# Layer 2's long product moved two groups on, its pairs turned by component; layer 0's destination records filled by ScalarE

### What is the reference?

```python
h = jnp.maximum(_layernorm(x, axis=-1), 0.0)
x = x + _L2_gnn_ref(h, edge_index, edge_attr_4, node_vec1, ...)
# inside, for layers 0 and 2: a0, a1 = scalars and vectors of the aggregated messages
u0 = einsum('nu,nv,uvw->nw', xs, a0, Wu_ss) + einsum('nui,nvi,uvw->nw', xv, a1, Wu_vv)
u1 = einsum('nu,nvi,uvw->nwi', xs, a1, Wu_sv) + einsum('nui,nv,uvw->nwi', xv, a0, Wu_vs)
```

### Which lines change?

In layer 0 ScalarE copies key, place and address into the staged records of 44 destination chunks, and GpSimd only waits for that and scatters. In layer 2 `multiply` and `sum_up` 5 stand in group 3 and not 1, the update in group 4 and not 2, and ScalarE's normalisation behind its copy of the turned tile. In both layers the products of pairs are turned component by component, and VectorE's `multiply` 0, 1 and 2 wait for one component each; `sum_up` 0 and 1 stand one place earlier; and VectorE reads the mixed own rows from PSUM, without ScalarE's copy.

```diff
@@ -465,10 +467,10 @@
             sp.wait_ge(filled_dram, 32)
             load_outer(0)
 
-            def load_attributes(k, s, at):
+            def load_attributes(k, s, at, done=chunk_loaded):
                 stage, wide, attrs = (stage_s, REC_S, a["attrs_4"]) if k == 0 else (stage_d, REC_D, a["attrs"])
                 sp.dma_start(stage[:, s, :, 2:wide].rearrange("p (q c) r -> p q c r", q=4),
-                             attrs.rearrange("p (q c) r -> p q c r", q=4)[:, :, bass.ds(at * 4, 4), :]).then_inc(chunk_loaded[s], 16)
+                             attrs.rearrange("p (q c) r -> p q c r", q=4)[:, :, bass.ds(at * 4, 4), :]).then_inc(done[s], 16)
 
             def chunk(i, first, last):
                 for s in range(1 if last else 2):
@@ -526,7 +528,7 @@
                         more(i, c)
                         if c < 2:
                             sp.wait_ge(chunk_scattered[c], i * (CHUNK * 16) + (SCATTERED[c] + CHUNK * 16))
-                            load_attributes(1, c, i * 2 + (2 + c))
+                            load_attributes(1, c, i * 2 + (2 + c), late_loaded)
 
                 def records(i):
                     for c in range(SLOTS):
@@ -565,20 +567,22 @@
             pool.affine_select(out=upto_b[:, :], in_=ones[:, :], compare_op=ALU.is_ge, fill=0.0, base=0,
                                pattern=[[-1, P]], channel_multiplier=1).then_inc(consts_ready, 1)
 
-            def scatter_chunk(k, s, c, early):
+            def scatter_chunk(k, s, c, early, filled=False):
                 stage = (stage_s, stage_d)[k]
                 slots = (slots_src, slots_dst)[k]
-                pool.wait_ge(chunk_loaded[s], 16)
-                pool.sem_clear(chunk_loaded[s])
-                if early:
-
-                    pool.wait_ge(addr_ready, c + 1)
-                    pool.tensor_tensor(seen[:, :], ones[:, 0:1], ones[:, 0:1], ALU.mult)
-                pool.tensor_copy(stage[:, s, :, 0].bitcast(I32).rearrange("p (q c) -> p q c", q=4), chunk_cols(key[1 - k], c))
-                pool.tensor_copy(stage[:, s, :, 1].rearrange("p (q c) -> p q c", q=4), chunk_cols(loc[k], c))
-                pool.tensor_copy(to[:, s, :].bitcast(I32).rearrange("p (q c) -> p q c", q=4), chunk_cols(addr[k], c)).then_inc(chunk_filled[s], 1)
-                pool.wait_ge(chunk_filled[s], 1)
-                pool.sem_clear(chunk_filled[s])
+                if not filled:
+                    pool.wait_ge(chunk_loaded[s], 16)
+                    pool.sem_clear(chunk_loaded[s])
+                    if early:
+
+                        pool.wait_ge(addr_ready, c + 1)
+                        pool.tensor_tensor(seen[:, :], ones[:, 0:1], ones[:, 0:1], ALU.mult)
+                    pool.tensor_copy(stage[:, s, :, 0].bitcast(I32).rearrange("p (q c) -> p q c", q=4), chunk_cols(key[1 - k], c))
+                    pool.tensor_copy(stage[:, s, :, 1].rearrange("p (q c) -> p q c", q=4), chunk_cols(loc[k], c))
+                    pool.tensor_copy(to[:, s, :].bitcast(I32).rearrange("p (q c) -> p q c", q=4), chunk_cols(addr[k], c)).then_inc(chunk_filled[s], 1)
+                done = late_filled if filled else chunk_filled
+                pool.wait_ge(done[s], 1)
+                pool.sem_clear(done[s])
                 for j in range(CHUNK):
                     pool.indirect_dma_start(out=slots, out_offset=bass.IndirectOffsetOnAxis(ap=to[:, s, j:j + 1], axis=0),
                                             in_=stage[:, s, j, :], in_offset=None).then_inc(chunk_scattered[s], 16)
@@ -622,7 +626,7 @@
                         for g in range(TURN):
                             gather(g, False)
                             if g in (2, 6):
-                                scatter_chunk(1, g // 4, i * 2 + (EARLY + g // 4), False)
+                                scatter_chunk(1, g // 4, i * 2 + (EARLY + g // 4), False, True)
                     with pool.Fori(NTILES - LATE_TURNS, NTILES) as i:
                         for g in range(TURN):
                             gather(g, False)
@@ -740,8 +744,18 @@
                 if layer == 2:
                     scale_outer(1)
 
+                def fill_chunk(s, c):
+
+                    act.wait_ge(late_loaded[s], 16)
+                    act.sem_clear(late_loaded[s])
+                    copy(stage_d[:, s, :, 0].bitcast(I32).rearrange("p (q c) -> p q c", q=4), chunk_cols(key[0], c))
+                    copy(stage_d[:, s, :, 1].rearrange("p (q c) -> p q c", q=4), chunk_cols(loc[1], c))
+                    copy(to[:, s, :].bitcast(I32).rearrange("p (q c) -> p q c", q=4), chunk_cols(addr[1], c)).then_inc(late_filled[s], 1)
+
                 if pairwise:
-                    def turn(i, edges, cur, prev):
+                    def turn(i, edges, cur, prev, fills=False):
+                        if fills:
+                            fill_chunk(0, i * 2 + EARLY)
                         if cur and prev:
                             old, tile = node_tiles(i - 2, 2)
                         elif cur:
@@ -753,7 +767,7 @@
                             spread_low(i)
                             empty(i)
                             spread_high(i)
-                        if prev:
+                        if prev and (layer == 0 or not cur):
                             norm_root(i, 2)
                             norm_rows(i, 2, old)
                         if cur:
@@ -761,11 +775,12 @@
                             act.wait_ge(n_mixed, i + ranks)
                             wait_for(act, b_used, i * 6 + (6 * half - 6))
                             copy(b_agg[0:NT, :], o[:, 0:F])
-                            copy(fin[0:NT, 0:F], o[:, F:2 * F])
                             copy(b_st[0:NT, 0:S], st_h[0:NT, 0:S])
                             for c in (1, 2):
                                 copy(b_st[0:NT, c * S:c * S + S], o[:, 0:S])
                             copy(b_h[0:NT, :], st_h[0:NT, :]).then_inc(b_staged, 1)
+                        if fills:
+                            fill_chunk(1, i * 2 + (EARLY + 1))
                         if prev and layer == 0:
                             act.wait_ge(p_turned, i - 1)
                             copy(p_t[:, 0:NT], bank(4, 0, NT))
@@ -773,6 +788,9 @@
                         if cur:
                             act.wait_ge(b_turned, i + half)
                             copy(b_t, bank(6, 0, 2 * NT)).then_inc(b_copied, 1)
+                        if prev and cur and layer == 2:
+                            norm_root(i, 2)
+                            norm_rows(i, 2, old)
                         if prev and layer == 0:
 
                             act.wait_ge(table_written, i * 16 + (TABLES[0] - 32))
@@ -781,11 +799,22 @@
                             act.wait_ge(p_done, i - 1)
                             act.dma_start(rows_of(table[1], old), proj[0:NT, :]).then_inc(table_written, 16)
                         if cur:
-                            act.wait_ge(b_pairs_turned, i + half)
+                            act.wait_ge(b_pairs_turned, i * 3 + 3 * half)
                             copy(pairs_t[:, 0:4 * NT], bank(6, 0, 4 * NT))
                             copy(pairs_t[:, 4 * NT:], bank(7, 0, 4 * NT)).then_inc(b_pairs_copied, 1)
 
-                    layer_turns(act, turn)
+                    if layer == 0:
+
+                        turn(0, True, False, False, True)
+                        turn(1, True, True, False, True)
+                        with act.Fori(2, NTILES - LATE_TURNS) as i:
+                            turn(i, True, True, True, True)
+                        with act.Fori(NTILES - LATE_TURNS, NTILES) as i:
+                            turn(i, True, True, True)
+                        turn(NTILES, False, True, True)
+                        turn(NTILES + 1, False, False, True)
+                    else:
+                        layer_turns(act, turn)
                 elif layer == 1:
                     def stage_wide(third, k, n):
 
@@ -990,12 +1019,12 @@
                 def turn_pairs(i):
 
                     pe.wait_ge(b_pairs, i + half)
-                    for c in range(8):
-                        for m in range(3):
+                    for m in range(3):
+                        for c in range(8):
                             at = m * V * V + c * P
                             last = mm(bank(6 + c // 4, (c % 4) * NT, (c % 4) * NT + NT), prod[0:NT, at:at + P], ident[0:NT, 0:NT],
-                                      start=(m == 0), stop=(m == 2), skip_group_check=True)
-                    last.then_inc(b_pairs_turned, 1)
+                                      start=(m == 0 and c % 4 == 0), stop=(m == 2), skip_group_check=True)
+                        last.then_inc(b_pairs_turned, 1)
 
                 def pairs_out(i):
                     pe.wait_ge(b_pairs_copied, i + half)
@@ -1342,7 +1371,7 @@
                     def pairs(i):
 
                         dve.wait_ge(b_staged, i + half)
```

(17 more changed lines are left out.)

### Where does the old version spend its time?

One profiled execution on the slowest core, in us unless ns is written; L12 is line 12 of the kernel. 1 busy time (PEld: TensorE's weight loads), 2 busy tenths in 40 slices (PEclk: granted clock), 3 DMA queues, 4 the chain that ended last, 5 costly groups with the idle time before them and its releaser, 6 DMA issues.

```text
span 7989.4 us, 100502 instructions
## 1 busy us (share of the span) xinstructions
PE 4958.0 (62%) x26618; PEld 3150.2 (39%) x26618; DVE 4905.9 (61%) x10772; ACT 1031.9 (13%) x3078; POOL 5232.5 (65%) x5570
## 2 busy tenths in 40 slices
PE   6447440255555455566888888676777766666665
PEld 1001000233334333344555555455555544444444
DVE  8999992155545455566777777467777776444443
ACT  0000000000110001011333333211111111001100
POOL 0778776777777777756666666465555553777775
PEclk9555555566666666678999999677777776555655
DMA  6000001222222222243333333522222224333335
GB/s 203 4 4 2 4 4 19 57 58 60 61 62 59 58 63 60 61 53 67 80 78 81 79 78 78 56 56 49 49 51 50 51 50 43 94 94 93 94 94 62
DMA packets 522656, 483.22 MB, mean 60 GB/s; under 512 B 350752, under 2 KB 429918, under 8 KB 520670
## 3 DMA queue, kind: packets, MB, share of 16 engines
q0 software_dynamic: 225280, 329.68, 20.4%
q1 hardware_dynamic: 284310, 144.74, 7.4%
q10 hardware_dynamic: 13000, 8.00, 0.3%
HBM read 405.94 MB, written 76.11 MB: 60 GB/s over the span
## 4 chain that ended last, share of the span: by engine, by line
POOL 25%; PE 22%; issue 19%; DMA 16%; DVE 14%; DVEq 2%; SPq 0%; POOLq 0%; ACT 0%; another core or an unknown queue 0%; ACTq 0%
POOL common L614 10%; POOL slots_src L583 8%; POOL slots_dst L583 7%; DMA late<-slots_dst 5%; DVE sums L1303 5%; DVE late L1373 3%; DMA late<-in_attrs 3%; DMA common<-table,late 3%; PE psum L936 3%; PE psum L935 3%; PE psum L1101 2%; PE psum L942 2%; DMA common<-table,common 2%; DMA common<-slots_src 2%; PE psum L996 2%
## 5 line engine op out<-in xcount | busy, mean ns | idle before, releaser
L942 PE MATMUL psum<-common 128*125 128x160 f32 (+1 forms) x5472 | 1466.1, 431 | 2212.9 <-DVE sums L1303 1918.6
L614 POOL DMA_INDIRECT common<-table,common x1824 | 1781.2, 977 | 1051.9 <-issue 520.1
L614 POOL DMA_INDIRECT common<-table,late x1824 | 1746.8, 958 | 933.2 <-issue 495.7
L942 PEld LDWEIGHTS psum<-common 128*125 128x125 f32 (+1 forms) x5472 | 1192.2, 267 | 2548.2 <-DVE sums L1303 2018.1
L1303 DVE TENSOR_TENSOR sums<-sums,psum 125x160 f32 (+2 forms) x3648 | 1160.6, 318 | 415.6 <-PE psum L942 104.8
L583 POOL DMA_INDIRECT slots_src<-late x784 | 880.0, 1122 | 275.1 <-issue 230.9
L583 POOL DMA_INDIRECT slots_dst<-late x784 | 760.3, 970 | 266.2 <-issue 215.7
L1320 DVE TENSOR_TENSOR common<-common,iota_row 128x100 f32<-128x100 f32 x456 | 119.0, 261 | 1166.2 <-DMA common<-table,common 1133.0
L907 PE MATMUL psum<-sums,upto_b 128*128 128x504 bf16 x392 | 235.2, 600 | 494.1 <-DVE sums L1228 494.1
L1320 DVE TENSOR_TENSOR late<-late,iota_row 128x128 f32<-128x128 f32 (+1 forms) x456 | 127.2, 279 | 668.9 <-DMA common<-table,late 660.1
L1164 DVE TENSOR_TENSOR sums<-sums,iota_row 128x504 bf16<-128x504 f32 x784 | 497.1, 673 | 0.2
(11 more groups left out here) (221 smaller groups left out, 7565.9 us busy)
## 6 DMA issues: line engine op xcount, KB each, us to landing
late<-slots_dst SPq DMA_DIRECT2D x152, 420.0 KB, 3.4
slots_dst<-late SPq DMA_DIRECT2D x1, 32025.0 KB, 92.7
common<-table,common POOLq DMA_INDIRECT x1824
common<-table,late POOLq DMA_INDIRECT x1824
late<-in_attrs SPq DMA_DIRECT2D x49, 544.0 KB, 5.0
slots_src<-late POOLq DMA_INDIRECT x784
slots_dst<-late POOLq DMA_INDIRECT x784
common<-slots_src SPq DMA_DIRECT2D x152, 36.0 KB
```

The source lines that it names most:

```text
L614: pool.indirect_dma_start(out=rows_x[:, s, t, :], out_offset=None, in_=table[layer], in_offset=bass.IndirectOffsetOnAxis(ap=rec[:, third, ...
L942: last = mm(o[0:high, :], hot[:, s, t, 0:high], rows_x[:, s, t, :], start=opens, stop=True, skip_group_check=True)
```

### How fast was the old version?

| what | value |
|---|---|
| median of 3 runs | 8011.08 us (7988.36 to 8039.31) |
| the profiled execution's own time | 7991.15 us |
| its span | 7989.4 us |
| busy: TensorE / VectorE / ScalarE / GpSimd | 4958.0 / 4905.9 / 1031.9 / 5232.5 us |
| 2500 to 3500 us (in layer 0), busy TensorE / VectorE / ScalarE / GpSimd | 524.39 / 521.83 / 100.23 / 736.61 us |
| 5200 to 6400 us (mostly layer 2), the same | 865.79 / 870.09 / 157.50 / 686.90 us |

### What happened to the run time?

Faster: a run takes 2.4% less time than it did.

The changed kernel takes 7817.47 us (median of 4 runs, 7804.68 to 7838.72) against 8009.89 us before: a ratio of 0.9758, 95% interval 0.9734 to 0.9783. The forecast was 7861 us. When the experiments were measured later, the kernel before took 7978.7 us (median of 7 runs, 7925.39 to 8021.44). Against that the changed kernel's median would be 161 us less and not 192, so the size of the gain is known to some 30 us only. The ratios given with the experiments are to these later runs.

A forecast was written before the change was run, and what follows sets the result against it. GpSimd, issuing gathers and scatters, was taken to set the pace in layer 0, and VectorE, with stalls for TensorE, in layer 2. Savings of 35 + 80 + 35 = 150 us off 8011 gave 7861 us, range 7770 to 7960.

The forecast's parts named there:

- one way to gain nothing: Layers 2 and 0: waits for gathers eat the gain, ScalarE holds up staging; about 8015 us; within 1% given 0.20.
- Fill by ScalarE: Layer 0: taking the record fill of 44 chunks off GpSimd saves at most 44 us, counted as 35 us.
- Pairs turned by component: Layer 2: VectorE's 3.3 us stall per tile for all 48 transposes goes; 82 us over 25, counted as 80.
- Long product moved: Layer 2: the long product runs while TensorE mixes; a new gather wait opens at group 3; 35 us in 25 turns.
- the 7.15 us of old stalls: Layer 2, per VectorE turn: 4.99 us for adds behind the mixing plus 2.16 us for a gather; 1.4 us counted won.

### Why was the prediction right, and where a term was off?

The forecast was 150 us less, in a range of 7770 to 7960 us; it became about 192 less, 7817 us. The main cause of the gain is that in layer 2 VectorE, which sets the pace there, hardly waits for TensorE any more. Its adds waited 85.0 us for TensorE before, mostly behind the mixing, and 6.0 after; its products waited 76.8 us for the turned pairs before and 19.3 after; and layer 2 went from 1622.1 to 1488.8 us. With the long product, the update and the normalisation put back in their old places layer 2 took 1559.2 us, with the pairs turned by position again 1564.8 us. The forecast had named one way to gain nothing, that the time won would return as waits for gathers: of the 136.5 us that went 22.2 did.

- Fill by ScalarE: forecast 35 us, at most 44. With the fill put back on GpSimd layer 0 was 36.9 us longer. The reading held: GpSimd issues one transfer after the other, so 1.0 us between two of them, 44 times, is time of the layer.
- Pairs turned by component: forecast 80 us in layer 2, as the wait for them would go. Undone alone it cost 76.0 us. That this is so near is partly luck: the wait itself shrank by 57.5 us only (76.8 to 19.3), and without the move this part, with the dropped copy, brings 62.9 us. The 76.0 us contain what the two parts give each other.
- Long product moved: forecast 35 us, 1.4 us a turn. Undone alone it cost 70.4 us, and without the turning by component it brings 57.3 us. This is the term that was mis-sized. The prediction saw the stall of 4.99 us behind the mixing go and a new wait for a gather open ahead of group 3, and set nearly all of the 7.15 us of old stalls against it. The new wait came, 4.33 us in one turn, but most of it stands in the place of waits for gathers that were there already (2.16 us ahead of group 4 in one turn of before). Over the layer they went from 173.2 to 195.4 us, 0.9 us a turn. The issue gaps ahead of the one-hot matrices, 27.2 us before and 5.1 after, went too, and the sum had left them out.
- Left out: layer 0 kept 23.5 us of its gain with the fill put back on GpSimd. Undoing the turning by component, with the order of the sums, cost layer 0 9.8 us, though VectorE's wait for the pairs there grew from 6.6 to 73.8 us: GpSimd sets the pace in that layer, and VectorE's wait for gathers shrank from 948.0 to 891.1 us. What the rest is, the dropped copy into `fin` among others, was not tried. In the traces 15.3 of the 23.5 us are shorter spans of the same 1805 GpSimd instructions (1638.09 to 1622.80 us); why they were shorter is open.

The prediction also had the long product run while TensorE mixes. In one turn of the changed kernel most of the mixing (5637.18 to 5642.7) runs under the new wait for a gather, and the product, from 5642.13, covers what follows it. The order does what was forecast, as the adds behind the mixing no longer wait, but by the times of this turn the product matters for a longer mixing more than for this one. That was not tried apart.

The two parts of layer 2 bring 57.3 and 62.9 us without each other but 133.3 together, 13 us more than their sum. With the move alone the products' wait for the turned pairs grows from 76.8 to 108.8 us: part of the gain is given back at the next wait for the same engine, and the other part of the change takes that wait away.

Another reading of the traces was that the move gained through the clock: the mixing of one turn took 9.72 us at a granted clock of 0.50 (1.2 GHz) before and 5.48 us at 1.00 (2.4 GHz) after. Over the 25 turns of the layer it took 8.8 us on average before and 6.0 after, some 70 us in all, which is just the size of what the move brought. With 4.46 us of matmuls put in front of the mixing in 24 turns TensorE was as long as before, and layer 2 stayed at 1479.7 us. The faster mixing is a by-product; what counts is that VectorE has other work until the scatter behind it is done.

### What carries over to other kernels?

When one engine sets the pace and waits for another at a fixed place in each turn, put a long independent piece of its work at that place, and let its first consumer wait for the first part of a batch rather than for all of it. Price such a move over the whole stretch: a new wait in one place often replaces older ones for the same thing, so compare totals by releaser and not single gaps. Two parts that remove waits for the same engine should be priced together, since removing one alone can lengthen the other.

### What did the runs show of the hardware?

Layer 1 has the same instructions in all six kernels, and its length follows the granted clock. Two of its stretches, in the kernel with the fill back on GpSimd and in the one with TensorE held up:

```profile
3616.10:5123.40 1507.30, 1318.44 (x12656) 803.40 (x12656) 992.31 (x3165) 454.58 (x1279) 871.70 (x913) 0.91 0.33 72
```

```profile
3626.30:5092.20 1465.90, 1271.78 (x12656) 780.92 (x12656) 992.43 (x3165) 454.35 (x1279) 871.55 (x912) 0.95 0.34 74
```

At 0.91 it takes 1507.3 and 1505.7 us, at 0.93 1481.8, at 0.94 1474.1, at 0.95 1465.9 and at 0.96 1449.3. That is 58 us in a layer that no edit touches; what sets its clock was not tried. The mean clock of a whole span says little: repeated runs of the changed kernel took 7813.53 us at 0.708 and 7821.4 us at 0.793. Much of such a difference can lie where it costs nothing: the sorting took 1440.9 us at 1.00 in the changed kernel's trace and 1440.4 us at 0.56 in that of before.

The mixing's clock differed with what TensorE did before it. The mixing of the two turns shown, before and after:

```profile
5658.68:5668.40 9.72, 9.72 (x25) 5.74 (x25) 2.88 (x8) 1.72 (x5) 6.83 (x7) 0.50 0.30 71
```

```profile
5637.18:5642.66 5.48, 5.48 (x25) 3.40 (x24) 2.49 (x7) 0.00 (x0) 4.25 (x5) 1.00 0.28 65
```

Before the change TensorE stood 5.92 us idle ahead of the last scatter, and the mixing right behind that scatter ran at 0.50 to its end. After, it stood 3.79 us idle ahead of the scatter before the last, worked 5.25 us at 0.50 through both scatters, and the mixing behind them ran at 1.00. The mixing ran at 0.50 throughout in 16 of the 25 turns before, and for a part of it faster in the other 9; after, it ran at 0.99 or 1.00 throughout in 21. The Trainium skill, "TensorE: Matmul & The Clock Gate", section "Part 1: The HAM clock gate", states that the throttled clock is the default and that activity releases it. The turns agree with that only in part: in the turn shown of before TensorE worked for 12.0 us without a break, scatter and mixing, and the clock stayed at 0.50. No run here shows why.

Before layer 0 the spans differ too: two of the six traces needed 1390 us for the sorting, the others 1440, with the same code. In each of the four long ones one of GpSimd's scatters by source, at about 670 us, took 71.6 us, and in the two short ones none took over 6 us. No run here shows why.
